# A mixture of experts with two dense and six sparse experts instead of one and seven, and expert rows stored per choice instead of added up in memory

**Profiler page.** The page is one execution under the profiler, slowest core; times in us unless marked ns, Lnnn a source line. Parts: engine busy times, 40 slices in busy tenths (PEclk is TensorE's granted clock), DMA queues, the critical chain, the costliest instruction groups (busy, mean ns, idle before and its releaser), DMA issues. The chain is left out here.

```text
span 1008.7 us, 29136 instructions
## 1 busy us (share of the span) xinstructions
PE 793.2 (79%) x11652; PEld 526.3 (52%) x11652; DVE 589.9 (58%) x1549; ACT 475.3 (47%) x813; POOL 421.1 (42%) x620
## 2 busy tenths in 40 slices
PE   3489999989999999998589999996278239887630
PEld 2256666656656666554356666664156226666430
DVE  3446666656656666562258887675868228766410
ACT  2246566644555544543135555553267138665300
POOL 5323333323332223310764444211377721777766
PEclk9789999999999999999879999999599758899865
DMA  6765566565633333313632322302011333453332
GB/s 188 162 136 116 107 127 141 123 138 117 154 110 108 112 113 111 96 56 80 138 104 75 81 65 64 79 20 64 6 50 46 135 109 98 77 81 40 32 32 26
DMA packets 72366, 93.72 MB, mean 93 GB/s; under 512 B 12144, under 2 KB 63280, under 8 KB 68400
## 3 DMA queue, kind: packets, MB, share of 16 engines
q1 hardware_dynamic: 58576, 80.93, 32.0%
q0 software_dynamic: 12128, 8.86, 6.2%
q10 hardware_dynamic: 1536, 2.16, 0.8%
HBM read 47.19 MB, written 45.12 MB: 92 GB/s over the span
## 5 line engine op out<-in xcount | busy, mean ns | idle before, releaser
L1025 ACT ACTIVATE PR<-BP 128x1024 f32<-128x1024 f32 x192 | 197.8, 1030 | 118.6 <-PE BP L715 80.3
L1309 DVE TENSOR_REDUCE negmax<-BP 128x8 f16<-128x1024 f32 x192 | 229.2, 1222 | 41.6 <-PE BP L680 20.4
L726 PE MATMUL BO<-PR,Vc 128*32 128x128 f32 x3072 | 125.0, 281 | 2.3 <-ACT PR L1025 1.4
L726 PEld LDWEIGHTS BO<-PR,Vc 128*32 128x32 f32 x3072 | 73.2, 110 | 34.3 <-issue 18.1
L1629 POOL DMA_INDIRECT out<-KA,orow x40 | 65.3, 1632 | 58.1 <-issue 53.0
L694 PE MATMUL BP<-KA,QA 64*128 64x128 f16 (+1 forms) x1536 | 77.2, 221 | 8.2 <-DMA swaps_b<-masks_b 8.2
L1342 DVE TENSOR_TENSOR X<-BW,X 128x128 f32<-128x128 f32 x64 | 18.6, 291 | 111.1 <-PE BW L782 111.1
L715 PE MATMUL BP<-SH,SEL 64*128 64x128 f16 x1536 | 76.4, 219 | 7.6 <-issue 7.6
L710 PE MATMUL BP<-QA,KA 64*128 64x128 f16 (+1 forms) x1536 | 77.9, 221 | 4.1 <-issue 2.6
L1620 POOL DMA_INDIRECT XE<-Z,sidx x64 | 70.8, 1106 | 19.8 <-issue 18.9
L1518 POOL TENSOR_SCALAR ve<-mv 128x4 f32<-128x4 f32 x24 | 5.5, 229 | 175.0 <-DVE mv L1208 175.0
(11 more groups left out here) (321 smaller groups left out, 2000.4 us busy)
## 6 DMA issues: line engine op xcount, KB each, us to landing
QA<-qstack_a SPq DMA_DIRECT2D x16, 384.0 KB
KA<-kstack_a SPq DMA_DIRECT2D x16, 384.0 KB
XE<-hid SPq DMA_DIRECT2D x8, 650.0 KB, 6.4
arena<-XE SPq DMA_DIRECT2D x7, 650.0 KB, 4.3
KA<-in_w SPq DMA_DIRECT2D x14, 256.0 KB, 4.1
QA<-qstack_b SPq DMA_DIRECT2D x16, 192.0 KB
KA<-kstack_b SPq DMA_DIRECT2D x16, 192.0 KB
QA<-qstack_c SPq DMA_DIRECT2D x16, 192.0 KB
```

The costliest lines, as they stand in the source:

```text
L726: last = pe.matmul(pvT[32 * hh:32 * hh + 32, (g // GS) * P:(g // GS + 1) * P], Vc[tile.par][:, h, :], PR[:, h, :], start=(g % GS == 0), st ...
L1025: nc.scalar.activation(PR[:, SL * u:SL * u + SL, :].rearrange("p h n -> p (h n)"), BP[u][:], ACT.Exp).then_inc(t["e"], 1)
L1309: nc.vector.tensor_reduce(negmax[:, :, SL * u:SL * u + HG], BP[u][:].rearrange("p (i h n) -> p i h n", i=2, h=HG), AX.X, ALU.max, negate=T ...
```

**Starting point.**

- measured, median of 3: 1016.87 us
- the profiled execution: 1010.62 us, its span 1008.7 us
- granted TensorE clock, mean: 0.907 of full speed
- busy: PE, DVE, ACT, POOL: 79%, 58%, 47%, 42%
- chain that ended last: POOL out L1629 9%, issue 7%, DMA out 2%, POOL XE L1620 1%

**Computes.**

```python
probs = jax.nn.softmax(x.astype(jnp.float32) @ router_weight, axis=-1)
top_p, top_i = jax.lax.top_k(probs, TOP_K)                 # 2 of 8
top_p = top_p / jnp.sum(top_p, -1, keepdims=True)
...
cap = int(np.ceil(N * TOP_K / N_EXP * CAP_F))
keep = within < cap
...
act = jax.nn.gelu(jnp.einsum('ech,ehf->ecf', exp_in, moe_w1), approximate=False)
exp_out = jnp.einsum('ecf,efh->ech', act, moe_w2).reshape(N_EXP * cap, H)
weighted = exp_out * padded_probs[:, None].astype(exp_out.dtype)
moe = jnp.zeros((N, H), exp_out.dtype).at[padded_ids].add(weighted)
return hidden_after_attn + moe.reshape(S, B, H)
```

**Patch.** Two experts (6 and 7) are computed densely, one after the other on each chunk; six stay sparse. The array YE in device memory has one row for each token and choice (2 x 4096) and some rows for empty slots. GpSimd writes each expert row to its row of YE without an addition, so no two rows meet, and the wait between experts goes. XC stays in core memory. At the end both halves of YE are read back in four quarters, VectorE adds them to each other and to XC, and each quarter is stored to the output. YE is filled with zeros ahead of time (stage b); the filling of XE moves to stage c. The one large addition of XC and HID ahead of the dense part is cut into chunks inside it.

```diff
-EX = E - 1
+ED = 2
+EX = E - ED
...
 def dense_loop(eng, phase):
 
-    for c in range(2):
-        phase(c, c)
+    for b in range(2):
+        for x in range(ED):
+            phase(ED * b + x, b, b, x)
     with eng.Fori(1, NC // 2 - 1) as i:
         for b in range(2):
-            phase(2 * i + b, b)
+            for x in range(ED):
+                phase(2 * ED * i + ED * b + x, 2 * i + b, b, x)
...
+        YE = scratch("YE", [2 * NTOK + 2 * CAP, D])
...
+            def clear_rows(j):
+
+                first = j * CAP
+                n = min(CAP, 2 * NTOK - first)
+                sp.dma_start(YE[first:first + n, :].rearrange("(p q) d -> p q d", p=P),
+                             fill[:, 0:n // P, 0:D]).then_inc(s_zero, 16)
...
-            sp.wait_ge(A["ad"], NC + 1)
-
-            sp.dma_start(a["out"][0:NTOK, :].rearrange("(p t) d -> p t d", p=P), XC[:]).then_inc(s_base, 16)
...
+            def back(j):
+
+                for k, dst in ((0, HID), (1, X)):
+                    rows_ = YE[k * NTOK:(k + 1) * NTOK, :].rearrange("(p t) d -> p t d", p=P)
+                    sp.dma_start(dst[:, bass.ts(j, T // 4)], rows_[:, bass.ts(j, T // 4)]).then_inc(s_back[j], 16)
+
+            sp.wait_ge(M["dn"], 3 * EX)
             for k in range(2):
                 sp.wait_ge(M["st"][k], 16 * NT * len(range(k, EX, 2)))
+            for j in range(4):
+                back(j)
+            out = a["out"][0:NTOK, :].rearrange("(p t) d -> p t d", p=P)
+            for j in range(4):
+                sp.wait_ge(s_sum, 2 * j + 2)
+                sp.dma_start(out[:, bass.ts(j, T // 4)], XC[:, bass.ts(j, T // 4)]).then_inc(s_base, 16)
+            sp.wait_ge(s_base, 64)
...
-            def phase_all(c, b):
+            def phase_all(m, c, b, x):
                 for f in range(FC):
-                    up_all(c, b, f)
-                    if f == 0 and not (isinstance(c, int) and c == NC - 1):
+                    up_all(m, c, b, x, f)
+                    if x and f == 0 and not is_last_chunk(c):
                         turn_all(c + 1, 1 - b)
-                    if not is_first(c):
-                        down_all(c - 1, 1 - b, f)
+                    if not is_first(m):
+                        down_all(m - 1, 1 - x, f)
...
-            tte(XC[:], XC[:], HID[:], ALU.add).then_inc(A["ad"], 1)
...
+            for j in range(4):
+                own = bass.ts(j, T // 4)
+                dve.wait_ge(s_back[j], 32)
+                tte(HID[:, own], HID[:, own], X[:, own], ALU.add).then_inc(s_sum, 1)
+                dve.wait_ge(s_sum, 2 * j + 1)
+                tte(XC[:, own], XC[:, own], HID[:, own], ALU.add).then_inc(s_sum, 1)
...
-            def add(e, k, before):
-                wait_apart(pool, M["st"][1 - k], before)
+            def send(e, k):
                 for j, (q0, m) in enumerate(GROUPS):
                     wait_apart(pool, M["ev"], 3 * e + j + 1)
                     for q in range(q0, q0 + m):
                         nc.gpsimd.indirect_dma_start(
-                            out=a["out"][:, :], out_offset=bass.IndirectOffsetOnAxis(ap=orow[k][:, q:q + 1], axis=0),
-                            in_=eo[k][:, q, :], in_offset=None, compute_op=ALU.add).then_inc(M["st"][k], 16)
-
-            pool.wait_ge(s_base, 16)
-            add(0, 0, 0)
-            add(1, 1, 16 * NT)
+                            out=YE[:, :], out_offset=bass.IndirectOffsetOnAxis(ap=orow[k][:, q:q + 1], axis=0),
+                            in_=eo[k][:, q, :], in_offset=None).then_inc(M["st"][k], 16)
+
+            for e in range(2):
+                send(e, e)
```

More of the change, by code:

```diff
@@ L129, in expert_loop @@
         phase(e, e, 0)
-    with eng.Fori(1, EX // 2) as i:
+    with eng.Fori(1, EX // 2 - 1) as i:
         for k in range(2):
             phase(2 * i + k, k, i)
-    phase(EX - 1, 0, EX // 2)
+    for k in range(2):
+        phase(EX - 2 + k, k, EX // 2 - 1)
 def dense_loop(eng, phase):
-    for c in range(2):
-        phase(c, c)
+    for b in range(2):
+        for x in range(ED):
+            phase(ED * b + x, b, b, x)
     with eng.Fori(1, NC // 2 - 1) as i:
         for b in range(2):
-            phase(2 * i + b, b)
+            for x in range(ED):
+                phase(2 * ED * i + ED * b + x, 2 * i + b, b, x)
     for b in range(2):
-        phase(NC - 2 + b, b)
+        for x in range(ED):
+            phase(ED * (NC - 2 + b) + x, NC - 2 + b, b, x)
 def is_last(e):
@@ L152, in is_first, with is_last_chunk @@
     return isinstance(e, int) and e == 0
+def is_last_chunk(c):
+    return isinstance(c, int) and c == NC - 1
 def build(nc, a):
@@ L249, in build @@
         held = [sb(f"held{i}", [P, NT, 2]) for i in range(2)]
+        beyond = sb("beyond", [P, NT])
         warm = sb("warm", [P, 1])
@@ L263, in build @@
         flat16 = [x[:].rearrange("p t d -> p (t d)").bitcast(F16) for x in (hid, X, HID, XC)]
[L264 to L268, removed]
+        flatz = Z[:].rearrange("p t d -> p (t d)").bitcast(F16)
+        hh, hl = ([part[:, 0:FC * CAP].rearrange("p (f n) -> p f n", f=FC) for part in parts]
+                  for parts in ((flat16[0], flat16[1]), (flatz, flat16[2])))
+        w1_all, w2_all = ([PR[:, (2 * x + i) * FC:(2 * x + i + 1) * FC].rearrange("p h n -> p (h n)")
+                           for x in range(ED)] for i in range(2))
+        wh1_all, wl1_all, wh2_all, wl2_all = ([QA[1][:, 4 * x + j] for x in range(ED)] for j in range(4))
         xh_all, xl_all = ([hi["q"][:], hi["k"][:]], [lo["q"][:], lo["k"][:]])
@@ L273, in build @@
         z_all = [v[:].rearrange("p h w -> p (h w)") for v in Vc]
-        gate_all = [sb(f"gate_all{i}", [P, T]) for i in range(2)]
+        gate_all = [sb(f"gate_all{x}", [P, T]) for x in range(ED)]
+        gate_part = [sb(f"gate_part{k}", [P, T]) for k in range(2)]
         whole = [full["q"][:], full["k"][:]]
@@ L332, in build @@
         s_scat = [sem(f"s_scat{k}") for k in range(2)]
-        M = {n: sem("m_" + n) for n in "tr xt xl up ga gh gl dn ev hr gi wh1 ws1 wh2 ws2".split()}
+        M = {n: sem("m_" + n) for n in "tr xt xl up ga gh gl dn ev hr gi fr wh1 ws1 wh2 ws2".split()}
         M |= {n: [sem(f"m_{n}{i}") for i in range(2)] for n in ("xe", "w1", "w2", "st")}
-        A = {n: sem("all_" + n) for n in "z tr xt xl up ga gh gl dn ev ad w wh ws gate".split()}
+        A = {n: sem("all_" + n) for n in "z tr xt xl up ga gh gl dn ev ad hs wh ws gate".split()}
+        A_w = [sem(f"all_w{x}") for x in range(ED)]
         s_cols, s_swap = sem("s_cols"), sem("s_swap")
         s_sel, s_zb = sem("s_sel"), sem("s_zb")
+        s_back, s_sum = [sem(f"s_back{j}") for j in range(4)], sem("s_sum")
         s_steps, s_narrow, s_wide = sem("s_steps"), sem("s_narrow"), sem("s_wide")
@@ L444, in work @@
                     fetch(w.s, w.c, w.c % 2)
+                if w.s and w.s.name == "c" and k == 3 and 0 < w.c <= EX:
+                    clear(w.c - 1)
                 if w.rc is not None and k == 2 and w.rc < NC - 1:
-                    clear(w.rc)
+                    clear_rows(w.rc)
                 if w.rc is not None and k == 3:
@@ L472, in _ @@
             sp.wait_ge(s_fill, 1)
-            clear(E - 1)
             sp.dma_start(a["out"][NTOK:NTOK + CAP, :].rearrange("(p q) d -> p q d", p=P),
@@ L503, in _ @@
             sp.wait_ge(SC.t["pv"], 2 * 3 * T)
-            sp.dma_start(w1_all, a["w1"][EX]).then_inc(A["w"], 16)
-            sp.dma_start(w2_all.rearrange("p (c d) -> p c d", c=FC),
-                         a["w2"][EX].rearrange("(c f) d -> f c d", c=FC)).then_inc(A["w"], 16)
-            sp.wait_ge(A["ad"], NC + 1)
-            sp.dma_start(a["out"][0:NTOK, :].rearrange("(p t) d -> p t d", p=P), XC[:]).then_inc(s_base, 16)
+            for x in range(ED):
+                sp.dma_start(w1_all[x], a["w1"][EX + x]).then_inc(A_w[x], 16)
+                sp.dma_start(w2_all[x].rearrange("p (c d) -> p c d", c=FC),
+                             a["w2"][EX + x].rearrange("(c f) d -> f c d", c=FC)).then_inc(A_w[x], 16)
             for q in s_scat:
@@ L812, in turn_all, with up_all @@
                 last.then_inc(A["tr"], 1)
-            def up_all(c, b, f):
+            def up_all(m, c, b, x, f):
                 if f == 0:
                     pe.wait_ge(A["xl"], c + 1)
-                wait(pe, A["ga"], FC * (c - 1) + f + 1)
+                    if isinstance(m, int) and m < ED:
+                        pe.wait_ge(A["ws"], 2 * m + 2)
+                wait(pe, A["ga"], FC * (m - 1) + f + 1)
                 o, at = [BK[2], BK[3], BO, BW][f][:], slice(f * P, (f + 1) * P)
-                pe.matmul(o, wh1_all[:, at], xh_all[b], start=True, stop=False)
-                pe.matmul(o, wh1_all[:, at], xl_all[b], start=False, stop=False)
-                pe.matmul(o, wl1_all[:, at], xh_all[b], start=False, stop=True).then_inc(A["up"], 1)
@@ L823, in down_all @@
-            def down_all(c, b, q):
+                pe.matmul(o, wh1_all[x][:, at], xh_all[b], start=True, stop=False)
```

(124 more changed lines are left out.)

16 lines of the change are left out of this document (4 added, 12 removed).

**Outcome.** Change in run time: -4.2%.

| | before | changed |
|---|---|---|
| measured median | 1018.5 us (4 runs, 1015.75 to 1028.09) | 981.36 us (4 runs, 968.44 to 986.81) |
| ratio, 95% interval | | 0.9577 (0.9456 to 0.9698) |
| span of the profiled run | 1008.7 us | 978.6 us |
| from the first dispatch scatter to the end | 285.3 us (723.4 to 1008.7) | 245.9 us (732.7 to 978.6) |

The ratio leaves disturbed executions out, so it isn't exactly the quotient of the medians. The last row is the one to work with. The change acts behind the attention layers, and the time at which these are done differs between the seven profiles of this study by 20 us: 723.4 us in the kernel before, 725.0 to 743.4 us in the others. By that measure the change saves 39.4 us.

What follows compares the result with a forecast made beforehand. GpSimd's adding scatters and landing waits bound the old end; then sparse arithmetic would: 837 + 2 + 6 x 15.5 = 932 us, leftover scatters and landing to 957, tail to 980, span 984, measured 992 us, range 979 to 1008.

Steps and rivals of the forecast that it cites:

- GpSimd will come every 1.33 us and no longer be the bound: Sparse experts: plain scatters without landing waits come every 1.33 us, ten in 13.3 us, less than one expert's 15.5 us of arithmetic.
- The strongest way to the other side: Expert scatters into rows read out of order still cost GpSimd 1.86 us each; with half-rate read-back the kernel takes 1028 us.
- The sparse part is then bound by arithmetic at 15.5 us an expert: Six sparse experts after the dense part: 166 matmuls each make 15.5 us, from 837 + 2 us to 932 us.
- a clock that had not fallen: Start of the sparse part: the six sparse experts start at once, with the clock not fallen.
- Then some 16 scatters that GpSimd has left, 22 us, and 2 to 3 us of landing: Behind the sparse arithmetic: GpSimd's remaining scatters and their landing take the kernel from 932 to 957 us.
- A tail of 27 us: Kernel end, unhidden: 2 us start, 14 us read-back, 3 us sums, 4 us last store, about 4 us to span end.
- as before: Kernel end: from 980 us, after the last store, about 4 us more to the end of the span.
- The second dense expert costs 46 us, in part hidden under the dispatch: Dense part: sixteen passes of 6.2 us, 99 us for 53, ending near 837 instead of 790 us, partly hiding dispatch scatters.
- The forecast end of the dispatch at 812 us: Dispatch scatters of tokens into XE were to end near 812 us, before the dense part's end near 837 us.

**Why the prediction had the mechanism right and its size too small.**

The prediction was 992 us, with a range of 979 to 1008 us, 2.4% below the kernel before. Measured was a ratio of 0.9577 (0.9456 to 0.9698), 4.2% below. The median of the changed kernel's four runs, 981.36 us, lies just inside the range; the ratio applied to the 1016.87 us of the kernel before gives 974 us, just below it. For the stretch from the first dispatch scatter to the end the prediction implied 260.6 us against 285.3 us, a gain of 24.7 us; the traces show 245.9 us, a gain of 39.4 us.

**The main cause.** The kernel before was bound at its end by GpSimd, which added the rows of seven experts to the output in memory one after the other and waited between experts. With one dense expert as before, but the rows written each to a place of its own without addition or wait (and the addition of XC and HID in chunks), the stretch fell from 285.3 us to 245.9 us, as far as with the full change, and the time to 0.9673 of before (0.9599 to 0.9747). Of these 39.4 us, 34.2 us lie behind the first expert rows and belong to the rows apart, their tail paid; 5.2 us lie ahead of them, and by the traces most of that belongs to the chunked addition (the last dispatch scatter starts 86.6 us after the first instead of 90.8 us), though no run has it alone; the second dense expert adds nothing. Within the 34.2 us the instruction counts more than the wait. An adding scatter holds GpSimd for 1.55 us at the median and a plain one for 0.96 to 1.08 us; in the changed kernel they came every 1.41 us on average, with the additions put back every 1.96 us. Putting the additions back into the changed kernel cost 33.0 us, putting the waits between experts back 9.5 us.

Four marks, in microseconds from the first dispatch scatter, show where forecast and trace part:

| | forecast | measured | the step alone: forecast, measured |
|---|---|---|---|
| first sparse transpose | 115.6 | 110.0 | 115.6, 110.0 |
| last sparse matmul | 208.6 | 210.3 | 93.0, 100.3 |
| last rows landed | 233.6 | 225.7 | 25.0, 15.4 |
| end of the span | 260.6 | 245.9 | 27.0, 20.2 |

**"GpSimd will come every 1.33 us and no longer be the bound": too strong.** The strongest way to the other side, that expert rows would cost 1.86 us each even without addition, did not happen. (Its sum of 1028 us leaves out the landing of the last rows.) But GpSimd came every 1.41 us on average, 14.1 us an expert, and not 13.3 us. The first rows of the first two experts were ready at 871.8 and 886.6 us, 14.8 us apart, so the two engines were nearly level: GpSimd worked from its first expert scatter to its last with only two gaps above 0.30 us, both of 0.86 us.

**"The sparse part is then bound by arithmetic at 15.5 us an expert", 93 us for six: too small, by 7 us.** The six experts took 100.3 us, 16.7 us each. Once the sparse part ran, 14.8 us an expert was even less than forecast. What the prediction put at nothing is the slow start: the first rows came 29.1 us after the first transpose, with 65 matmuls in the first 17.4 us, TensorE idle for 5.3 us of them and a clock of 0.90, although the prediction had counted on a clock that had not fallen.

**"Then some 16 scatters that GpSimd has left, 22 us, and 2 to 3 us of landing": the term that was missed by most, 25 us for 15.4 us.** Behind the last matmul 11 scatters were left, every 1.27 us, and the last one landed 2.2 us after its start. That this term was too large by 9.6 us and the one before it too small by 7.3 us is luck: the two nearly cancel.

**"A tail of 27 us": the largest miss that nothing cancels, with 6.8 us.** From the landing of the last rows to the end of the span the changed kernel took 20.2 us (958.4 to 978.6). The read-back of 4.2 MB was sized well: 14.6 us from its first issue, where 16 us was forecast. The last sums took 2.5 us, where 3 us was forecast. The failed step is the end: 4 us for the last store and another 4 us to the end of the span "as before", and from the last sum to the end of the span it was 3.0 us. The stores of the first three quarters had run beside the read-back, so little more than the last store of 0.5 MB was left. The 4 us "as before" are in the trace of the kernel before, whose span goes on for more than 4 us after its last scatter has moved its data:

```profile
1003.00:1004.00 1.00, 0.00 (x0) 0.00 (x0) 0.00 (x0) 0.00 (x0) 0.00 (x0) 0.50 0.71 66
1004.00:1005.00 1.00, 0.00 (x0) 0.00 (x0) 0.00 (x0) 0.00 (x0) 0.00 (x0) 0.50 0.00 0
```

In the four kernels that end with stores, store and end together took 3.0 to 3.4 us. What fills those 4 us behind an adding scatter the runs don't show.

**"The second dense expert costs 46 us, in part hidden under the dispatch": right in size.** From the first to the last matmul of the second matrix the dense part took 97.2 us instead of 48.7 us, 48.5 us more. It started 5.1 us earlier after the first dispatch scatter (12.7 instead of 17.8 us), since the addition of 4.4 us no longer stood ahead of it, which the prediction put at nothing. So the last dense matmul came at 109.9 us, 3.7 us earlier than forecast, and the sparse part followed at once instead of 2 us later. (The forecast end of the dispatch at 812 us took 11.5 us of busy time for elapsed time; the last dispatch scatter started at 814.2 us. Nothing hung on it.) What the prediction did not weigh is what that expert brings. Two dense experts with the rows still added in memory took 273.9 us, 11.4 us less than before, of which some 5 us would be the chunked addition's; two dense experts with the rows apart took the same 245.9 us as one. A sparse expert cost 21 us while the additions were the bound and 14.8 us afterwards, and against one dense expert with the same chunked addition the second dense pass has the first rows ready 15.1 us later (139.1 instead of 124.0 us). Both edits relieve the same engine, so their gains don't add up.

**Why the waits were there.** In the kernel before an expert's scatters waited 3.2 us for those of the expert before to land, as both may add to the same token. The Trainium skill, "DMA: Bandwidth & Descriptors", section "Rules for kernel authors", says that an accumulating transfer reads its destination and writes it later, and that another write that lands in between is lost. No run here shows a lost addition, since the kernel before waits and the changed one gives every choice a row of its own; the runs show only the price of that wait.

**What to carry to other kernels.**

When an engine that issues transfers with an addition in memory is the bound, it can pay to give every contribution a row of its own and to sum in core memory at the end: here each scatter became 0.55 us cheaper, the waits between experts went, and the stretch from the last scatter to the end grew from 7.8 to 22.4 us. Before taking two remedies for one bound, price each of them behind the other, since the second may be worth nothing once the first has moved the bound. Give each side edit a term too: cutting one long addition into chunks seems to have brought 5 us here. And a term taken over "as before" for the end of the span belongs to the work that ended it; where other work ends it, sum the tail anew.

**What the runs showed of the hardware.**

An adding scatter costs GpSimd itself more, not only the memory: at the shortest 1.55 us against 0.96 us for 128 rows of 512 bytes (means of 1.63 and 1.10 us), with a gap of 0.30 us behind either, and mostly 3.2 to 3.3 us instead of 2.2 to 2.3 us from issue to landing. Here are the scatters of the kernel before, and who waited for them:

```profile
L1629 POOL DMA_INDIRECT out<-KA,orow x40: 1549/1552/2068, 854.0 to 1000.9; - x40
...
  DVE orow L1462: 32.2, 5
  POOL out L1629: 5.6, 2
```

VectorE, too, waited 32.2 us for these landings before it could write the row numbers of a later expert. The record of such a scatter ends before its data lands: the last one of the changed kernel is on record for 0.96 us and landed 2.23 us after its start. The Trainium skill, "Perfetto Trace Analysis", section "DMA Instruction — SWDGE (GPSIMD)", says that the profiler's end is when the last descriptor is written and not when the data has moved; the trace agrees.

Work of VectorE can also go with a longer scatter. The one dispatch scatter that started beside VectorE's addition of 4.42 us took 5.05 us; in the six kernels without that addition the longest dispatch scatter took 1.36 to 1.50 us. No run puts this addition alone back.

The tail moved data faster than the 295 GB/s that the prediction took from a 4 us window in which a load of sparse tokens (650 KB) and loads of weights moved, and nothing filled the start and the end of it. Two windows of the changed kernel inside and over the whole tail:

```profile
966.00:969.00 3.00, 0.00 (x0) 0.00 (x0) 2.54 (x3) 0.00 (x0) 0.00 (x0) 0.50 1.03 418
...
958.50:978.60 20.10, 0.00 (x0) 0.00 (x0) 9.80 (x8) 0.00 (x0) 0.00 (x0) 0.50 0.84 313
```

With the last four loads of 512 KB in flight and a store beside them 418 GB/s were reached over 3 us. The Trainium skill, "DMA: Bandwidth & Descriptors", section "Specifications", gives 435 GB/s as the ceiling of the fabric; the window stays just under it.

What stays open: the attention layers ended at 723.4 us in the profile of the kernel before and between 725.0 and 743.4 us in the six others. The change also moves the filling of XE into stage c, and no run puts it back, so a cost of a few microseconds there can't be told from the spread between runs. The stretches of the experiments are of one profile each.
